# A residual graph layer with layer norm: two of four sums of each seven-product piece made on GpSimd

## The diff under test

The two subtractions in one instruction, `A21 - A11` and `A21 - A22` (128 x 1024 outputs, written to SA and SB), go from VectorE's queue to GpSimd's, with the three waits that stood before them: for the piece to land, for the low part of the previous piece's sums, and for the drain in a new pass. A new semaphore tells VectorE that they are made; VectorE then makes SC and the fourth sum as before. GpSimd has nothing else to do in this kernel. The places in VectorE's and ScalarE's order stay.

```diff
+        @block.gpsimd
+        def _(pool):
+
+            for q, k in SEVENS:
+                n = q * PIECES + k
+                raw = adj_raw[:, n % RAW, :, :]
+                pool.wait_ge(adj_landed[n % RAW], landing(n) * 16)
+                if SUMS[q, k] > 1:
+                    pool.wait_ge(lo_made, LO[SEVENS[SUMS[q, k] - 2]])
+                if q > 0 and k == SEVEN[q][0]:
+                    pool.wait_ge(v_made, q)
+                nc.gpsimd.tensor_tensor(adj_sum[:, SA:SB + 1, :], raw[:, A21:A21 + 1, :].broadcast_to((P, 2, COLS)),
+                                        raw[:, A11:A22 + 1, :], ALU.subtract).then_inc(first_sums_made, 1)
...
             def form_sums(q, k):
                 n = q * PIECES + k
                 raw, mixed = adj_raw[:, n % RAW, :, :], adj_sum
-                dve.wait_ge(adj_landed[n % RAW], landing(n) * 16)
-                if SUMS[q, k] > 1:
-                    dve.wait_ge(lo_made, LO[SEVENS[SUMS[q, k] - 2]])
-                if q > 0 and k == SEVEN[q][0]:
-                    dve.wait_ge(v_made, q)
-                done = (SUMS[q, k] - 1) * 2
-                nc.vector.tensor_tensor(mixed[:, SA:SB + 1, :], raw[:, A21:A21 + 1, :].broadcast_to((P, 2, COLS)),
-                                        raw[:, A11:A22 + 1, :], ALU.subtract).then_inc(sum_steps, 1)
-                dve.wait_ge(sum_steps, done + 1)
+                dve.wait_ge(first_sums_made, SUMS[q, k])
                 nc.vector.tensor_tensor(mixed[:, SC, :], mixed[:, SA, :], raw[:, A22, :],
                                         ALU.subtract).then_inc(sum_steps, 1)
-                dve.wait_ge(sum_steps, done + 2)
+                dve.wait_ge(sum_steps, SUMS[q, k])
                 nc.vector.tensor_tensor(raw[:, A21, :], raw[:, A12, :], mixed[:, SC, :],
                                         ALU.add).then_inc(sums_made, 1)
```

More of the change, by code:

```diff
@@ L173, in gnn_resnorm @@
         t_made = sem("t_made")
+        first_sums_made = sem("first_sums_made")
         sum_steps = sem("sum_steps")
```

## The computation

```python
def reference(x, adj, t, weight):          # x 4096x256, adj 4096x4096, weight 256x256, float32
    ts = t[0]
    support = x @ weight
    y = (1.0 - ts) * support + ts * (adj @ support)
    return layernorm(x + y, axis=-1)       # eps 1e-5, no scale or bias
```

## Baseline

| | kernel before |
|---|---|
| time, median of 3 | 372.81 us |
| time of the profiled execution | 372.79 us |
| its span | 371.0 us |
| TensorE matmul busy | 363.3 us (98%) |
| VectorE busy | 319.6 us (86%) |
| ScalarE busy | 202.8 us (55%) |
| GpSimd busy | 0.2 us |
| HBM traffic over the span | 227 GB/s |
| TensorE's granted clock | 0.999 |

### One profiled run, no edit

The page is one execution under the profiler, slowest core; times in us unless marked ns, Lnnn a source line. Parts: engine busy times, 40 slices in busy tenths (PEclk is TensorE's granted clock), DMA queues, the critical chain, the costliest instruction groups (busy, mean ns, idle before and its releaser), DMA issues.

```text
span 371.0 us, 4277 instructions
## 1 busy us (share of the span) xinstructions
PE 363.3 (98%) x1710; PEld 303.0 (82%) x1710; DVE 319.6 (86%) x360; ACT 202.8 (55%) x189; POOL 0.2 (0%) x4
## 2 busy tenths in 40 slices
PE   8999999999999999999999999999999999999993
PEld 4888888788898888888888888888889888888892
DVE  4788799999999998858999997985998998869586
ACT  5767567742735787454343598553363458654012
POOL 0000000000000000000000000000000000000000
PEclk9999999999999999999999999999999999999999
DMA  7999865568374795676624668559356458674002
GB/s 215 394 401 403 341 227 204 215 224 322 142 229 168 239 325 197 212 309 249 226 115 147 254 243 309 197 215 351 131 196 228 168 198 321 223 278 171 2 0 113
DMA packets 19667, 84.42 MB, mean 228 GB/s; under 512 B 2240, under 2 KB 3008, under 8 KB 11712
## 3 DMA queue, kind: packets, MB, share of 16 engines
q1 hardware_dynamic: 18496, 79.70, 59.1%
q10 hardware_dynamic: 1152, 4.46, 3.1%
HBM read 79.95 MB, written 4.19 MB: 227 GB/s over the span
## 4 chain that ended last, share of the span: by engine, by line
PE 79%; DVE 9%; DMA 6%; issue 2%; SPq 1%; ACT 1%; DVEq 0%; ACTq 0%
PE banks L746 73%; DMA adj_raw<-adj_cols 6%; PE banks L816 5%; DVE adj_lo L485 3%; PE banks L876 1%; DVE adj_sum L447 1%; SPq L248 1%; DVE adj_lo L490 1%; DVE x_lo L514 1%; DVE adj_lo L467 1%; DVE adj_sum L450 1%; DVE adj_raw L453 1%; ACT adj_hi L313 1%; SPq L234 0%; PE banks L857 0%
## 5 line engine op out<-in xcount | busy, mean ns | idle before, releaser
L746 PE MATMUL banks<-adj_hi,x_hi 128*128 128x512 f32 (+1 forms) x400 | 153.2, 383 | 0.3 <-DVE adj_lo L485 0.3
L746 PE MATMUL banks<-adj_lo,x_hi 128*128 128x512 f32 (+1 forms) x400 | 153.1, 383 | 0.0
L746 PE MATMUL banks<-adj_hi,x_lo 128*128 128x512 f32 (+1 forms) x400 | 153.1, 383 | 0.0
L485 DVE TENSOR_TENSOR adj_lo<-adj_raw,adj_hi 128x2048 fp32r<-128x2048 f32 x57 | 130.0, 2286 | 19.1 <-ACT adj_hi L313 14.3
L313 ACT ACTIVATE adj_hi<-adj_raw 128x2048 fp32r<-128x2048 f32 x39 | 74.4, 1914 | 44.6 <-PE banks L746 22.2
L746 PEld LDWEIGHTS banks<-adj_hi,x_hi 128*128 128x128 f32 x400 | 75.2, 188 | 15.3 <-issue 0.6
L746 PEld LDWEIGHTS banks<-adj_hi,x_lo 128*128 128x128 f32 x400 | 75.2, 188 | 14.6
L746 PEld LDWEIGHTS banks<-adj_lo,x_hi 128*128 128x128 f32 x400 | 75.2, 188 | 14.5
L315 ACT ACTIVATE adj_hi<-adj_raw 128x1024 fp32r<-128x1024 f32 x20 | 21.2, 1059 | 32.9 <-PE banks L746 31.7
L321 ACT ACTIVATE adj_hi<-adj_sum 128x1536 fp32r<-128x1536 f32 x20 | 29.8, 1489 | 14.5 <-PE banks L746 14.5
L490 DVE TENSOR_TENSOR adj_lo<-adj_sum,adj_hi 128x1536 fp32r<-128x1536 f32 x20 | 35.0, 1751 | 1.2 <-ACT adj_hi L321 1.2
(11 more groups left out here) (88 smaller groups left out, 300.4 us busy)
## 6 DMA issues: line engine op xcount, KB each, us to landing
adj_raw<-adj_cols SPq DMA_DIRECT2D x59, 1024.0 KB, 4.8
rows_x<-x_rows SPq DMA_DIRECT2D x31, 256.0 KB, 6.0
z<-x_cols SPq DMA_DIRECT2D x16, 256.0 KB, 5.1
adj_raw<-adj_cols SPq DMA_DIRECT2D x12, 256.0 KB, 6.9
out<-rows_x ACTq DMA_DIRECT2D x3, 1024.0 KB, 4.1
adj_raw<-adj_cols SPq DMA_DIRECT2D x4, 512.0 KB, 8.5
out<-rows_x ACTq DMA_DIRECT2D x1, 768.0 KB, 3.3
rows_x<-x_rows ACTq DMA_DIRECT2D x2, 128.0 KB, 4.7
```

Of the source, the lines that this page charges most:

```text
L485: nc.vector.tensor_tensor(adj_lo[:, s, :, :], adj_raw[:, n % RAW, :, :], adj_hi[:, s, :, :].bitcast(F32), ALU.subtract).then_inc(lo_made, 1)
L746: mm = nc.tensor.matmul(ps, wp, ap[:, s, b, cols], start=(first and i == 0), stop=(last and i == 2))
```

## Timing with the edit

Slower: a run takes 2.0% more time than it did.

The changed kernel takes 380.51 us (median of 5, 378.99 to 381.12) against 372.81 us, a ratio of 1.0204 with an interval of 1.0188 to 1.022. The profiled execution is the fastest of the five, 378.99 us, with a span of 377.2 us against 371.0 us.

The account below looks back on a forecast made before the run. TensorE was taken to bound the kernel, with VectorE on the chain only in the first pass. That pass adds 0.4 to 3.6 us, later passes' delay fits their slack: 375.5 us, range 373.0 to 381.0 us.

Parts of the forecast that it names:

- TensorE bounds the kernel and VectorE's freed time is worth nothing: Whole kernel: TensorE is busy 98% of the span, so time off VectorE brings nothing except in the first pass, to 70.33 us.
- GpSimd takes double, about 2.45 us: Each moved subtraction: 2.45 us on GpSimd with the handover, double VectorE's 1.23 us, which was the lower bound.
- The way to a faster kernel that the prediction named: Overlap works and GpSimd takes under 2 us, so the first pass shortens: 372.0 us; faster by over 0.3% given 4%.
- The first pass costs 0.4 us without and 3.6 us with exclusion: Pieces 9, 11, 13: piece 9 adds 1.2 us; the others -0.4 us each if engines overlap, +1.2 us each if not.
- the upper end: First pass, +3.6 us at 70.33 us: pieces 11 and 13 add 1.2 us each because the engines exclude each other.
- The lower end: First pass, +0.4 us at 70.33 us: GpSimd starts pieces 11 and 13 early, with 1.6 us to overlap VectorE's forming.
- The later passes gain at pieces 3 and 5 and their 3.2 us of slack in front of piece 12 holds: Pieces 3 and 5 gain about a microsecond; later ones add about 2 us by piece 12, within 3.2 us slack.

## Review

### Why the prediction was right in direction and wrong in size

**The main cause.** The GpSimd subtraction takes 2.41 us for VectorE's 1.22, and once it runs, a VectorE instruction that reads two SBUF tiles waits for its end, so its longer turn cannot be hidden under such work of VectorE. With GpSimd only writing zeros for nearly the same time (2.35 us) in the same place, the kernel took 374.68 us; with the real subtraction 379.31 us, against 372.86 us for the kernel before: of 6.45 us, 4.6 come from the exclusion and 1.8 from the length. With a single 0.96 us memset in its place it took 372.43 us, no more than the 372.68 us of the kernel before in the same series, and in the changed kernel VectorE starts 0.02 us after GpSimd's end, so the handover is not the cost.

The Trainium skill, SBUF — State Buffer, section "Who interferes with whom", states that a VectorE instruction with two SBUF inputs contends with a GpSimd instruction that reads SBUF, not with one that only writes it, and that this contention is an exclusive lock. The traces agree: 0.29 us become 2.37 beside the subtraction and stay 0.29 beside the memsets. Additions with one input in PSUM ran beside the subtraction at an unchanged length (three in 1.88 us).

**TensorE bounds the kernel and VectorE's freed time is worth nothing: right.** With the single memset, VectorE was busy 22.9 us less (296.7 against 319.6 us) and the kernel took 372.43 us against 372.68 us, a ratio of 0.9991 (0.9982 to 1.0001): no gain clear of noise.

**GpSimd takes double, about 2.45 us: right.** 2.41 us is measured. The way to a faster kernel that the prediction named, a turn of under 2 us that overlaps VectorE's work, was shut on both counts. The Trainium skill, GPSIMD Engine Reference, section "Elementwise — side-by-side cycle accounting", has a ratio of 1.96 for a two-input add over 2048 columns; here, over 1024 outputs, it is 2.41 / 1.22 = 1.98.

**The first pass costs 0.4 us without and 3.6 us with exclusion: with exclusion about right, without it one step wrong.** Piece 12 of that pass started 3.05 us later in one profile of the changed kernel and 72.72 - 70.33 = 2.4 us later in the other. With the first pass alone on GpSimd the kernel lost 3.6 us (376.32 against 372.68). That this equals the upper end is in part luck: its profiled execution had a delay of 2.5 us and 1.6 us more from a spell at half the granted clock, which the prediction did not have. The lower end rested on GpSimd starting on piece 11 at 52.21 us, as soon as the previous low part is made. The raw data of that piece were not there. Even in the kernel before, its load was issued at 47.17 us and landed at 53.10 us. In the kernel whose GpSimd only writes zeros for 2.35 us it was issued at 48.62 us and GpSimd started at 54.71 us, and the pass lost 1.7 us. A buffer is loaded again only when an older low part is made, so the delay at piece 9 pushed the load of piece 11 by 1.45 us.

**The later passes gain at pieces 3 and 5 and their 3.2 us of slack in front of piece 12 holds: the step that failed.** The prediction put these passes at no cost. The second pass lost 3.06 us in one profile of the changed kernel and 3.8 us in the other. With the second pass alone on GpSimd the kernel took 376.46 us, 3.8 us more; its fastest execution, the only one profiled, took 374.03 us and lost 1.24 us in that pass, and where the others lost the rest is open. In the changed kernel neither gain came in the second pass: at piece 3 GpSimd's turn held up the low part of z by 2.0 us (4.37 us for 2.36), at piece 5 the data landed only at 112.39 us and VectorE stood 1.68 us, and at piece 7 an 8-column instruction took 2.27 us. Towards its end, the loop of a sum, a low part and a 4.8 us load took 10.87 us for two pieces where TensorE takes 10.20 us, so the slack shrank further with every two pieces. The prediction had added shifts to VectorE's queue and had not compared this loop with TensorE's pace. TensorE then waited at pieces 8, 10 and 12 (1.3, 0.4 and 0.4 us idle). In the third pass the slack held, but barely: it was 3.1 us before and 0.15 us in the changed kernel, and no gain was seen at pieces 3 and 7 there either (the low part of z 4.48 us for 2.36, the 8-column instruction 2.27 us). The third and fourth pass alone on GpSimd cost 373.25 - 372.68 = 0.6 us together. VectorE has less to do at the beginning of these passes (no weight to split, no forms for piece 3); that this is the reason was argued and not tried.

So the forecast of 375.5 us had the sign and roughly the first pass, and missed the second pass's 3 to 4 us; the time of 380.51 us lies near the top of its range of 373.0 to 381.0 us. About 1.2 us of it (380.51 against 379.31 us in a second series) is not explained.

### What to carry to other kernels

Before work is given to GpSimd, look at what VectorE is to do in the meantime: if its instructions read two SBUF tiles and GpSimd's does too, the two take turns, and the move turns 1.2 us of work into 2.4 us of waiting. The two ran side by side here only where VectorE had one SBUF input (PSUM as the other) or where GpSimd only wrote. Even then the move need not pay: with GpSimd writing for 2.35 us this kernel lost 1.8 us, and with 0.96 us it gained nothing clear of noise, as TensorE is the bottleneck. And a slack in front of the bottleneck is no budget to be spent once: take the loop that refills the buffers, add the new length, and compare it with the bottleneck's time for the same pieces.

### What was not expected of the hardware

- The exclusion goes both ways, and a small instruction waited as long as a larger one: one over 8 columns 2.1 us, like one over 128 columns. GpSimd's own turn grew from 2.41 to 3.12 us when VectorE was ahead of it. In that case three VectorE instructions went through one close behind the other (0.68, 0.28 and 0.28 us) before GpSimd began; a second profile shows the same, with 3.10 us.
- A wait of about 2 us on TensorE was followed in one execution (with the first pass alone on GpSimd), and not in two profiles of the changed kernel with a gap of the same length, by about 3 us at a granted clock of 0.50, which cost 1.6 us more than the wait itself.
